# A fused RWKV, attention and expert layer: order of the first phase's steps, squares on ScalarE, X1 on VectorE, and the place of a transpose in attention

## Chip, cores and metric

The kernel runs on one core of a Trainium2 chip. The metric is the device time of one execution in microseconds. The engines work side by side, each through its own list of instructions in order: TensorE (PE), VectorE (DVE), ScalarE (ACT), GpSimd (POOL) and the queue that issues most DMAs (SyncE, SP). They meet only through semaphores: `then_inc` raises one when an instruction is done, `wait_ge` holds an engine's list until it has reached a count.

## What is computed

The input x is 2 x 2048 x 256 in float32. Two sublayers stand one behind the other, each as x + layernorm(f(layernorm(x))):

```python
# first sublayer (ln: layer norm over the channels)
xa = ln(x); xx = shift(xa)                    # shift by one token
k, v, r = ((xa*m + xx*(1-m)) @ W.T for m, W in ...)
out_t = (e1*aa + e2*v_t) / (e1*bb + e2)       # aa, bb, pp: states carried over the tokens
x = x + (sigmoid(r) * out) @ Wo.T
xc = ln(x); xk2, xr2 = mixes of xc and shift(xc)
kk = square(relu(xk2 @ ffn_Wk.T))
x = x + sigmoid(xr2 @ ffn_Wr.T) * (kk @ ffn_Wv.T)
# second sublayer: q, k, v; softmax attention with 16 heads of 16; Wo; then 8 experts, top 2
h1 = gelu(xt @ W1 + b1); ye = h1 @ W2 + b2
```

## The kernel before

The program has stages in a row: the first phase (`rwkv_phase`: the first sublayer, and the q, k and v products of the second), attention (`attention_phase`), routing and experts, and the combination. The change touches the first two.

**The first phase** handles 8 chunks of 256 tokens of both batches, 512 tokens side by side. It is written per engine as `step(i, par)`, called by `chunks` for i from -2 to 8, of which four steps are a hardware loop. Step i treats several chunks at a time: the channel mix of chunk i, the time mix (the scans) of i+1, the loads, norm and k, v, r products of i+2, and the final norm and q, k, v of i-1. Nothing else sets the order: an engine does what its `step` lists, and waits where a semaphore says so. In a step these things matter:

- VectorE: `x2 = sg * KV` (line 352, the tile `sig`, called the gate product here) when the channel mix of chunk i-1 is out of TensorE; statistics of the next x and of x2; `mix2` (290), which mixes xc for the channel mix in two halves, m = 0 for the product with `ffn_wk` and m = 1 for the one with `ffn_wr`; the normalise of x2 (281); `wkv_scan` (307 to 314: four scans of the running maximum pp, then z, the tile `k_over_max`); n1, the normalise of x for chunk i+2; statistics of X1 and n3, the normalised X1 of chunk i-1; `wkv_sums` and `wkv_output` (319 to 346: eight scans, a reciprocal, and last `rw`, which the profile names `num`); the rest of the q and k split (381); the residual x1 (385); `mix` (299); the normalise n2.
- POOL: x2 + x1; the reciprocal roots `rstd` (199 for n2 and x2, 204 with its two small products for x and X1); X1 = x2 + xres (240); the squares of the 8 hidden tiles, one by one (215); `input_term` (247); the third part of the q and k split, part2 (251).
- ScalarE: the copies out of PSUM (relu, 431; xa and xc, 421; hT, the turned n3, 508; the first parts of q and k, 518; v_aug, 522; part1, 531), the exponents and exponentials (437, 441), the sigmoid (499), the tiles h0 and h1 (445) and the products of `mix_tmp` and `mix2_tmp` (468, 458).
- TensorE: channel-mix-in (8 products of `ffn_wk`) with the gate product's `ffn_wr` behind it (both in `channel_mix_in`), the turn of n1, in `qkv` the turn of n3 and the q, k and v products, attention-out (`wo` on `rw`), channel-mix-out (`ffn_wv` on the squared hidden tiles), the turn of n2, and the three projections. "Turn" is a transpose by the identity (551).

q and k are handed on as three bf16 parts (`qk_parts`), v as `v_aug`. PSUM has eight banks, named by the constants in the diff. `mix2_tmp` writes into hidden tiles 0 to 3, so a relu into them waits for mix2.

**Attention** goes through 32 windows of 512 queries, each in 16 tiles of 128 keys (kt). In every tile TensorE computes four transposed score products (`scores`, h = 0 to 3, into a ring of three PSUM banks, each read by one exponential on ScalarE), the values product of the tile before (`values`), and two `job`s, which compute scores again for the row maxima of the next window (VectorE reduces them). Tile 13 (`TURN_KT`) of a window also turns those maxima: POOL splits them in bf16 parts, TensorE transposes them (`turn`, 825), ScalarE copies them (`turned`, 881), and SP stores them in four pieces as extra rows of `q_stack` (774), on which the next window waits. The turn takes a slot in the ring too, which `ring` and `turn_ring` count.

Of the kernel before, what the change touches and what calls it, by code (L numbers as in the profile page):

```python
# [17 lines left out]
CT = 256  # L18
# [18 lines left out]
def rwkv_phase(nc, x, vecs, w, out_scr):  # L37

# [5 lines left out]
    with ExitStack() as ctx:  # L44
# [64 lines left out]
        KV, R2, V, ATT, N1T, N2T, N3T = 0, 4, 0, 6, 6, 2, 0  # L109
# [31 lines left out]
        with nc.Block() as block:  # L141
# [44 lines left out]
            def _(pool):  # L186
# [24 lines left out]
                def squares(i, hs):  # L211
                    if exists(i):
                        for h in hs:
                            pool.wait_ge(S("relu"), 8 * i + h + 1)
                            pool.tensor_tensor(hid[:, h, :], hid[:, h, :], hid[:, h, :], ALU.mult).then_inc(
                                S("hid"), 1)

                def step(i, par):
# [14 lines left out]
                    if exists(i - 1):  # L233
                        rstd("3", i - 1)
                        pool.wait_ge(S("norm3"), i)
                        pool.wait_ge(S("x_res_loaded"), 32 * i)
                        wait(pool, S("X1_stored"), 32 * (i - 1))
                        wait(pool, S("h1"), i - 1)
                        wait(pool, S("n3"), i - 1)
# [8 lines left out]
                    if exists(i - 1):  # L248
                        for m in range(4):
                            pool.wait_ge(S("part1"), 4 * (i - 1) + m + 1)  # L250
                            pool.tensor_tensor(parts[:, m // 2, m % 2, 2, :], rest[:, m],
                                               parts[:, m // 2, m % 2, 1, :], ALU.subtract).then_inc(S("part2"), 1)
# [6 lines left out]
            def _(v):  # L259
# [25 lines left out]
                def mix2(i):  # L285
                    wait(v, S("r2"), i)
                    for m, name in enumerate(("cm_k", "cm_r")):
                        v.wait_ge(S("mix2_tmp"), 2 * i + m + 1)
                        for d in range(CH):
                            ins = v.scalar_tensor_tensor(mx2[:, m, d], xc[:, d, :, 1:CT + 1], col(name, d),  # L290
                                                         mt2[:, m, d], ALU.mult, ALU.add)
                        ins.then_inc(S("mixed2"), 1)
# [54 lines left out]

                def step(i, par):
                    if exists(i - 1):
                        v.wait_ge(S("sig"), i)  # L350
                        v.wait_ge(S("kv"), i)
                        v.tensor_tensor(x2[:], sg[:], tok(KV), ALU.mult).then_inc(S("kv_read"), 1)
                    if exists(i + 2):
                        v.wait_ge(S("x_loaded"), 32 * (i + 3))
                        stats_pair("0", xin)
                    if isinstance(i, int) and i == -2:
                        constants()
# [3 lines left out]
                    if exists(i):  # L361
                        mix2(i)
                    if exists(i - 1):
                        normalise("3", x2, x2, rs["3"], i - 1).then_inc(S("norm3"), 1)
                    if exists(i + 1):
                        wkv_scan(i + 1)
                    if exists(i + 2):
                        wait(v, S("n1T"), i + 2)
                        normalise("0", n1, xin, rs["0"][:, 1, :], i + 2).then_inc(S("n1"), 1)
                    if exists(i - 1):  # L370
                        v.wait_ge(S("X1"), i)
# [1329 lines left out]
```

## Time and profile before

Three runs took 2973.39 to 2974.51 us, 2973.83 in the median. The profiled execution took 2978.03 us, of which its span, on which all stretches below are, is 2976.4.

| stretch of the profiled execution | us | TensorE | VectorE | ScalarE | POOL |
|---|---|---|---|---|---|
| whole span | 2976.4 | 82% | 65% | 56% | 18% |
| first phase up to the first gate product (149.56) | 149.6 | 74.4 | 87.7 | 63.4 | 30.5 |
| one middle chunk (149.56 to 216.94) | 67.4 | 60.4 | 56.7 | 39.9 | 28.0 |
| five chunks, 149.56 to 487.08 | 337.5 | | | | |
| last gate product to the end of the phase (658.94) | 47.3 | 14.9 | 10.7 | 8.8 | 12.2 |
| attention (738.54 to 2078) | 1339.5 | 1296.1 | 1166.6 | 1129.2 | 43.9 |
| behind it | 898.4 | 615.9 | 267.2 | 226.7 | 228.6 |

Columns behind the length are the microseconds for which an engine was busy. A timeline row tells start, length, engine, line, operation, output and inputs, the number of instructions merged in it and, in brackets, how long the engine was idle before and what released it. A float32 product counts two matrix multiplies in the profile for each one in the program. The granted clock is TensorE's, as a share of 2.4 GHz.

### The profile page before, as it was taken

How to read it: one execution, taken by the hardware profiler on the slowest of the kernel's cores; microseconds unless marked ns; L12 is line 12 of the kernel's file. 1: busy time of each engine (PE TensorE's matmuls, PEld its weight loads, DVE VectorE, ACT ScalarE, POOL GpSimd, SP SyncE). 2: the span in 40 equal slices, each digit the busy share in tenths (PEclk: the TensorE clock that was granted, in tenths of full speed). 3: DMA queues.
4: the chain of work that ended last, by engine and by line, in shares of the span. 5: the costliest groups of instructions: out<-in, count | busy, mean ns of one | idle time of the engine just before them, and what ended most of it. 6: DMA issues, size and time to landing. Idle time of an engine off the chain costs nothing. (4 is left out here: it accounts for less than half of the span.)

```text
span 2976.4 us, 52988 instructions
## 1 busy us (share of the span) xinstructions
PE 2434.7 (82%) x20034; PEld 1260.8 (42%) x20035; DVE 1923.8 (65%) x2460; ACT 1680.6 (56%) x3348; POOL 524.0 (18%) x592
## 2 busy tenths in 40 slices
PE   3699998844999999999999999998570599999940
PEld 1455555520222222222222222222460499999940
DVE  5688887516898999999898999992341122222226
ACT  4465566310888888888888888887110234334410
POOL 1244343331000000000000000000005311111146
PEclk8899999975999999999999999999775799999975
DMA  2022221249203030300303030000755111111136
GB/s 85 8 64 64 78 63 57 64 103 307 33 16 59 9 62 9 56 18 22 48 16 58 9 62 9 23 9 9 201 148 189 56 36 37 35 35 37 37 95 202
DMA packets 151638, 188.00 MB, mean 63 GB/s; under 512 B 14400, under 2 KB 121920, under 8 KB 151328
## 3 DMA queue, kind: packets, MB, share of 16 engines
q1 hardware_dynamic: 139344, 150.97, 20.2%
q0 software_dynamic: 12112, 34.49, 3.4%
q8 instruction: 128, 2.10, 0.3%
q14 instruction: 54, 0.44, 0.0%
HBM read 111.61 MB, written 73.40 MB: 62 GB/s over the span
## 5 line engine op out<-in xcount | busy, mean ns | idle before, releaser
L908 DVE TENSOR_REDUCE part_max<-ps_scores 128x2 f32<-128x1024 f32 x1024 | 1205.2, 1221 | 172.7 <-PE ps_scores L816 146.5
L892 ACT ACTIVATE probs<-ps_scores_t 128x512 f32<-128x512 f32 x2048 | 1106.3, 595 | 213.8 <-PE ps_scores_t L833 154.5
L833 PE MATMUL ps_scores_t<-q_stack,k_stack 99*32 99x512 bf16 (+1 forms) x8192 | 636.4, 383 | 12.6 <-DMA q_stack<-neg_max_rows 6.3
L846 PE MATMUL ps_ctx<-probs,v_tiles 128*32 128x512 f32 x4096 | 537.1, 596 | 8.4 <-ACT probs L892 6.6
L816 PE MATMUL ps_scores<-k_stack,q_stack 64*128 64x512 bf16 x2048 | 376.3, 395 | 64.4 <-DMA q_stack<-scr_parts 43.1
L833 PEld LDWEIGHTS ps_scores_t<-q_stack,k_stack 99*32 99x32 bf16 (+1 forms) x8192 | 187.0, 96 | 467.4 <-ACT probs L892 285.5
L1424 ACT ACTIVATE xn<-e_xt,expert_vec 128x128 f32<-128x128 f32 x142 | 57.3, 453 | 417.7 <-PE e_xt L1376 417.7
L1386 PEld LDWEIGHTS e_up<-xn 128*128 128x128 f32 x2272 | 266.4, 193 | 6.1 <-DVE xn L1459 1.4
L1386 PE MATMUL e_up<-xn 128*128 128x128 f32 x2272 | 267.0, 276 | 2.0 <-DVE xn L1459 1.0
L816 PEld LDWEIGHTS ps_scores<-k_stack,q_stack 64*128 64x128 bf16 x2048 | 93.1, 93 | 398.9 <-issue 241.6
L1398 PE MATMUL e_down<-expert_w,xn 128*128 x1136 | 256.8, 379 | 0.0
L1465 DVE TENSOR_TENSOR xn<-e_down,expert_b 128x256 f32<-128x256 f32 x71 | 30.1, 424 | 339.8 <-PE e_down L1398 339.8
L1398 PEld LDWEIGHTS e_down<-expert_w,xn 128*128 128x128 f32 x1136 | 210.4, 190 | 25.7
L947 POOL TENSOR_TENSOR neg_max_parts<-neg_max,neg_max_parts 128x16 bf16<-128x16 f32 x32 | 6.7, 208 | 981.0 <-DVE neg_max L914 981.0
L1367 POOL DMA_DIRECT2D scr_y_slots<-xn x71 | 83.5, 1175 | 439.1 <-DVE xn L1465 439.1
L846 PEld LDWEIGHTS ps_ctx<-probs,v_tiles 128*32 128x32 f32 x4096 | 94.4, 107 | 147.5 <-ACT probs L892 109.9
L1435 ACT ACTIVATE xn<-e_up,xn 128x128 f32<-128x128 f32 x568 | 154.4, 393 | 2.9 <-PE e_up L1386 2.9
L564 PE MATMUL ps<-mixed,ffn_wk 128*128 128x512 f32 x256 | 116.5, 606 | 13.5 <-ACT hidden L431 7.0
L558 PE MATMUL ps<-ffn_wv,hidden 128*128 128x256 f32 x512 | 111.9, 379 | 1.2 <-ACT v_aug L522 1.2
L1116 PE MATMUL r_ps<-r_wo,r_ctx 128*128 128x256 f32 x256 | 71.7, 451 | 46.9 <-DVE r_ctx L1180 46.9
L1376 PE MATMUL e_xt<-xn 128*128 128x128 f32 x142 | 27.4, 275 | 100.5 <-DMA xn<-scr_x_slots 100.5
L1458 DVE COPY xn<-expert_b 128x8 f32 x71 | 13.3, 188 | 145.1 <-issue 134.8
(201 smaller groups left out, 2251.8 us busy)
## 6 DMA issues: line engine op xcount, KB each, us to landing
expert_w<-in_W SPq DMA_DIRECT2D x16, 1024.0 KB, 14.1
scr_parts<-qk_parts SPq DMA_DIRECT2D x16, 768.0 KB, 6.4
k_stack<-scr_parts SPq DMA_DIRECT2D x96, 128.0 KB, 10.1
q_stack<-scr_parts SPq DMA_DIRECT2D x96, 128.0 KB, 10.6
scr_x_slots<-expert_zero_row SPq DMA_DIRECT2D x1, 9088.0 KB, 38.1
xn<-scr_x_slots SPq DMA_DIRECT2D x71, 128.0 KB, 2.0
scr_y_slots<-xn POOLq DMA_DIRECT2D x71, 128.0 KB, 2.8
scr_v_aug<-v_aug SPq DMA_DIRECT2D x16, 512.0 KB, 3.5
```

The costliest lines, as they stand in the source:

```text
L558: ins = pe.matmul(tok(bank)[:, q, :], lhs(k, q), rhs[:, k, :], start=(k == 0), stop=(k == n - 1))
L564: ins = pe.matmul(ps[:, bank, :], wt[:, d, o * P:(o + 1) * P], rhs(d), start=(d == 0), stop=(d == CH - 1))
L816: ins = pe.matmul(psM[:, n % 2, i, :], qst[lead(h), par, h, QW * qc + P * a:QW * qc + P * a + P], kst[lead(h), par, h, QW * c:QW * c + QW] ...
L833: ins = pe.matmul(psS[c:c + COLS, n % 3, :], kst[all_rows(h), par, h, kt * P + c:kt * P + c + COLS], qst[all_rows(h), par, h, QW * qc:QW * ...
L846: ins = pe.matmul(psC[32 * h:32 * h + 32, :], vt[:, kt, 32 * h:32 * h + 32], pb[kt % 2][:, h, :], start=(kt == 0), stop=(kt == KT - 1))
L892: act.activation(pb[kt % 2][:, h, :], psS[:, ring(w, kt, h) % 3, :], ACT.Exp, scale=DH ** -0.5).then_inc(S("ring_read"), 1)
L908: v.tensor_reduce(pmx[:, 2 * p:2 * p + 2, a, c], psM[:, n % 2], AX.X, ALU.max).then_inc(S("max_read"), 1)
L1116: ins = pe.matmul(tok[b][:, q, :], cx[b][:, g, q * P:(q + 1) * P], wo[:, g, :], start=(g == 0), stop=(g == GROUPS - 1))
L1367: pool.dma_start(yout[j], y[:]).then_inc(S("y_stored"), 16)
L1386: ins = pe.matmul(psU[par][:, f, :], own[par][:, d, f * P:(f + 1) * P], xT[:, d, :], start=(d == 0), stop=(d == CH - 1))
L1398: ins = pe.matmul(psD[par][:, 0:C], hT[par][:, f, :], w2[:, f, e, :], start=(f == 0), stop=(f == FT - 1))
L1435: ins = act.activation(hT[par][:, f, :], psU[par][:, f, :], ACT.Gelu_apprx_tanh, bias=bias[par][:, f:f + 1])
```

## The change

In the first phase:

- Squares: POOL's eight go; ScalarE squares all eight hidden tiles in one instruction, behind the sigmoid and xa.
- X1 = x2 + xres moves from POOL to VectorE, straight behind the normalise of x2 (`norm_x2`). Its drains replace the semaphore `norm3`.
- n3 is turned by TensorE between channel-mix-in and the gate product, into banks 6 and 7 (was 0 and 1); n1 is turned into banks 0 and 1, behind the gate product. ScalarE copies hT ahead of the sigmoid. In `values` and elsewhere the waits follow the new banks.
- VectorE: only the first half of mix2 stands ahead of the scans; x2's normalise, X1 and the second half behind them; X1's statistics ahead of n1.
- Beginning (`first`): ScalarE waits only for the first constants; n1 of chunk 0 is normalised ahead of the constants, n2 ahead of `mix`; the projections of chunk 1 stand before the attention-out of chunk 0. End (`last`): channel-mix-out of chunk 7 goes ahead of q, k and v of chunk 6, and the last copies have a new order.

In attention the turn, its copy and its slot in the ring move from behind score product h = 1 of tile 13 to behind h = 3.

```diff
-        KV, R2, V, ATT, N1T, N2T, N3T = 0, 4, 0, 6, 6, 2, 0
+        KV, R2, V, ATT, N1T, N2T, N3T = 0, 4, 0, 6, 0, 2, 6
...
                     if exists(i - 1):
                         rstd("3", i - 1)
-                        pool.tensor_tensor(X1[:], x2[:], xres[:], ALU.add).then_inc(S("X1"), 1)
-                    squares(i, range(0, 3))
+                    if isinstance(i, int) and i == N:
+                        split(N - 2)
                     if exists(i - 1):
                         rstd_pair("4", i - 1)
-                    squares(i, range(3, 8))
...
+                def norm_x2(i):
+                    normalise("3", x2, x2, rs["3"], i)
+                    v.drain()
+                    v.wait_ge(S("x_res_loaded"), 32 * i + 32)
+                    wait(v, S("X1_stored"), 32 * i)
+                    wait(v, S("h1"), i)
+                    v.tensor_tensor(X1[:], x2[:], xres[:], ALU.add).then_inc(S("X1"), 1)
+                    v.drain()
...
+                def last():
+                    channel_mix_out(N - 1)
+                    v.wait_ge(S("x2"), N)
+                    stats("3", x2)
+                    norm_x2(N - 1)
+                    split(N - 2)
+                    stats_pair("4", X1)
+                    norm_n3(N - 1)
+                    split(N - 1)
...
-                            if h == 0:
+                            if h == 2:
                                 act.wait_ge(S("mixed2"), 2 * i + 2)
...
                     relus(i, range(7, 8))
+                    turned_n3(i - 1)
+                    act.wait_ge(S("r2"), i + 1)
+                    wait(act, S("X1"), i)
+                    act.activation(sg[:], tok(R2), ACT.Sigmoid).then_inc(S("sig"), 1)
+                    x_normed(i + 2, par)
+                    act.drain()
+                    act.activation(hid[:], hid[:], ACT.Square).then_inc(S("hid"), 1)
...
+                def values(i):
+                    if exists(i + 3):
+                        pe.wait_ge(S("xa"), i + 4)
...
                 def channel_mix_out(i):
-                    pe.wait_ge(S("hid"), 8 * i + 8)
-                    wait(pe, S("v_aug"), i)
+                    pe.wait_ge(S("hid"), i + 1)
+                    if exists(i + 1):
+                        wait(pe, S("v_aug"), i)
...
+                    channel_mix_in(i)
+                    if exists(i - 1):
+                        turn_n3(i - 1)
+                    channel_mix_gate(i)
                     if exists(i + 2):
                         turn_n1(i + 2)
...
                     if exists(i - 1):
-                        qkv(i - 1)
-                    if exists(i + 1):
-                        attention_out(i + 1)
-                    if exists(i):
-                        channel_mix_out(i)
+                        qk(i - 1)
+                        values(i - 1)
+                    attention_out(i + 1)
+                    channel_mix_out(i)
...
-            return 1 + 4 * (KT * w + kt) + h + w + (w + 1 < NWIN and (kt > TURN_KT or kt == TURN_KT and h >= 2))
+            return 1 + 4 * (KT * w + kt) + h + w + (w + 1 < NWIN and kt > TURN_KT)
...
                         scores(w, kt, 1)
-                        if kt == TURN_KT and w + 1 < NWIN:
-                            turn(w + 1)
                         if w + kt > 0:
                             values(KT * w + kt - 1)
                         scores(w, kt, 2)
                         scores(w, kt, 3)
+                        if kt == TURN_KT and w + 1 < NWIN:
+                            turn(w + 1)
                         for n in jobs_at(w, kt):
                             job(n)
```

How the instructions now stand on the engines is shown at three places. First VectorE in the loop of the first phase, from x2's normalise (`sig<-sig`) to n3 (`n<-X_tile`); `k_over_max` ends the scans. Before:

```order
L281 TENSOR_SCALAR sig<-sig,mean_var,rstd 128x256 x4
L306 ISA
L307 COPY scan<-scan 128x12
L311 SCALAR_TENSOR_TENSOR scan<-decay_rows,scan,k 128x256 x4
L314 TENSOR_TENSOR k_over_max<-k,scan 128x1024
L34 REGISTER_ALU
L281 TENSOR_SCALAR n<-x_in,mean_var,rstd 128x256 x4
L262 BN_STATS stats<-X_tile 128x6 x4
L265 BN_AGGR mean_var<-stats 128x2 x4
L274 TENSOR_SCALAR rstd<-mean_var 128x4
L275 TENSOR_SCALAR rstd<-mean_var 128x4
L281 TENSOR_SCALAR n<-X_tile,mean_var,rstd 128x256 x4
```

After:

```order
L272 TENSOR_SCALAR sig<-sig,mean_var,rstd 128x256 x4
L347 ISA
L350 TENSOR_TENSOR X_tile<-sig,x_res 128x1024
L279 REGISTER_ALU
L281 SCALAR_TENSOR_TENSOR mixed<-xc,vec,hidden 128x512 x2
L253 BN_STATS stats<-X_tile 128x6 x4
L256 BN_AGGR mean_var<-stats 128x2 x4
L265 TENSOR_SCALAR rstd<-mean_var 128x4
L266 TENSOR_SCALAR rstd<-mean_var 128x4
L34 REGISTER_ALU
L272 TENSOR_SCALAR n<-x_in,mean_var,rstd 128x256 x4
L272 TENSOR_SCALAR n<-X_tile,mean_var,rstd 128x256 x4
```

x2's normalise moved from ahead of the scans to behind `k_over_max`, with X1 and half of mix2 (`mixed<-xc`) behind it, and n1's normalise (`n<-x_in`) from ahead of X1's statistics to behind them.

TensorE in the loop, from the end of channel-mix-in to attention-out (`att_wo`); `ps<-ident,n` are turns. Before:

```order
L558 MATMUL ps<-ffn_wr,mixed 128x256 x8
L585 REGISTER_ALU
L551 MATMUL ps<-ident,n 128x128 x8
L592 REGISTER_ALU
L551 MATMUL ps<-ident,n 128x128 x8
L598 REGISTER_ALU
L564 MATMUL ps<-hT,q_w 128x512 x4
L600 REGISTER_ALU
L564 MATMUL ps<-hT,k_w 128x512 x4
L558 MATMUL ps<-v_w,hT 128x256 x8
L558 MATMUL ps<-att_wo,num 128x256 x8
```

After:

```order
L664 MATMUL ps<-ident,n 128x128 x8
L691 REGISTER_ALU
L693 ISA
L671 MATMUL ps<-ffn_wr,mixed 128x256 x8
L700 REGISTER_ALU
L702 REGISTER_ALU
L664 MATMUL ps<-ident,n 128x128 x8
L718 REGISTER_ALU
L677 MATMUL ps<-hT,q_w 128x512 x4
L677 MATMUL ps<-hT,k_w 128x512 x4
L671 MATMUL ps<-v_w,hT 128x256 x8
L671 MATMUL ps<-att_wo,num 128x256 x8
```

The turn of n3 moved from behind the gate product (`ffn_wr`) and n1's turn to ahead of both.

TensorE in attention, tile 13 of a window; `ps_ctx` is the values product, `ps_scores<-` a job. Before:

```order
L833 MATMUL ps_scores_t<-q_stack,k_stack 32x512 x8
L825 MATMUL ps_scores_t<-ident_bf,neg_max_parts 128x128
L846 MATMUL ps_ctx<-probs,v_tiles 32x512 x4
L833 MATMUL ps_scores_t<-q_stack,k_stack 32x512 x8
L816 MATMUL ps_scores<-k_stack,q_stack 128x512 x4
L833 MATMUL ps_scores_t<-q_stack,k_stack 32x512 x8
```

After:

```order
L983 MATMUL ps_scores_t<-q_stack,k_stack 32x512 x8
L996 MATMUL ps_ctx<-probs,v_tiles 32x512 x4
L983 MATMUL ps_scores_t<-q_stack,k_stack 32x512 x8
L975 MATMUL ps_scores_t<-ident_bf,neg_max_parts 128x128
L966 MATMUL ps_scores<-k_stack,q_stack 128x512 x4
L983 MATMUL ps_scores_t<-q_stack,k_stack 32x512 x8
```

The transpose of the maxima moved behind the values product and two more score products.

## Rows read from the trace of the kernel before

**Rows 1.** Table of stretches: start:end, length, busy time by engine, clock, DMA.
```profile
284.56:351.94 67.38, 61.18 (x210) 38.19 (x209) 56.67 (x93) 39.91 (x62) 28.49 (x23) 0.95 0.23 71
...
487.08:556.49 69.41, 59.53 (x202) 37.59 (x201) 48.34 (x73) 32.87 (x49) 25.51 (x20) 0.98 0.20 61
...
556.49:611.63 55.14, 45.74 (x160) 29.37 (x157) 15.21 (x36) 18.67 (x31) 20.97 (x18) 0.94 0.25 77
...
738.54:2078.00 1339.46, 1296.12 (x14287) 373.05 (x14287) 1166.57 (x1015) 1129.16 (x2110) 43.91 (x155) 1.00 0.17 30
```

**Rows 2.** Timeline of VectorE, one chunk: start, length, what, xcount [idle <-releaser].
```profile
284.56 1.22 DVE L352 TENSOR_TENSOR sig<-sig,ps 128x1024 f32<-128x1024 f32 x1 [5.04 <-PE ps L558]
...
294.76 5.45 DVE L311 TENSOR_TENSOR_SCAN scan<-decay_rows,scan,k 128x256 f32<-128x256 f32 x4
...
302.73 1.40 DVE L262 BATCH_NORM_STATS2 stats<-X_tile 128x6 f32<-128x256 f32 x4
...
308.43 2.83 DVE L281 TENSOR_SCALAR n<-X_tile,mean_var,rstd 128x256 f32<-128x256 f32 x4 [2.68 <-POOL rstd L204]
...
312.32 4.99 DVE L322 TENSOR_TENSOR_SCAN scan<-exps,scan 128x256 f32<-128x256 f32 x4
317.38 2.67 DVE L327 TENSOR_TENSOR_SCAN scan<-exps,scan,den 128x256 f32<-128x256 f32 x4
...
351.94 1.22 DVE L352 TENSOR_TENSOR sig<-sig,ps 128x1024 f32<-128x1024 f32 x1 [4.90 <-PE ps L558]
```

**Rows 3.** Timeline of TensorE, same chunk.
```profile
320.61 6.12 PE L564 MATMUL ps<-hT,q_w 128*128 128x512 f32 x8 [4.55 <-ACT hT L508]
...
334.30 3.72 PE L558 MATMUL ps<-att_wo,num 128*128 128x256 f32 x16 [0.68 <-DVE num L346]
```

**Rows 4.** Timeline of TensorE, the same chunk's channel mix.
```profile
295.46 8.75 PE L564 MATMUL ps<-mixed,ffn_wk 128*128 128x512 f32 x20
```

**Rows 5.** Timeline of POOL and VectorE: the X1 add, and a root at the start.
```profile
6.94 1.71 POOL L204 TENSOR_TENSOR rstd<-rstd,minus_half 128x8 f32<-128x8 f32 x1 [4.27 <-DVE rstd L275]
...
8.00 0.61 DVE L405 TENSOR_SCALAR decay_rows<-decay_rows,decay 128x256 f32<-128x256 f32 x2
...
294.66 2.35 POOL L240 TENSOR_TENSOR X_tile<-sig,x_res 128x1024 f32<-128x1024 f32 x1 [2.06 <-DVE sig L281]
```

**Rows 6.** Timeline of TensorE and VectorE, the last chunk.
```profile
563.76 16.01 PE L564 MATMUL ps<-mixed,ffn_wk 128*128 128x512 f32 x32 [6.51 <-DVE mixed L290]
...
622.37 1.41 DVE L262 BATCH_NORM_STATS2 stats<-X_tile 128x6 f32<-128x256 f32 x4 [2.45 <-POOL X_tile L240]
...
626.39 1.38 DVE L281 TENSOR_SCALAR n<-X_tile,mean_var,rstd 128x256 f32<-128x256 f32 x4 [1.84 <-POOL rstd L204]
```

**Rows 7.** Timeline of ScalarE, the chunk of rows 2.
```profile
301.55 1.33 ACT L437 ACTIVATE exps<-k_over_max,decay 128x512 f32<-128x512 f32 x2 [3.50 <-DVE k_over_max L314]
...
312.81 1.91 ACT L441 ACTIVATE exps<-exps 128x2048 f32<-128x2048 f32 x1
```

**Rows 8.** Timeline of VectorE, chunk 1: the product that ends in `rw`.
```profile
128.26 1.23 DVE L346 TENSOR_TENSOR num<-num,den 128x1024 f32<-128x1024 f32 x1
```

**Rows 9.** Timeline of TensorE and SP, end of a window of attention.
```profile
1025.19 0.62 PE L833 MATMUL ps_scores_t<-q_stack,k_stack 99*32 99x512 bf16 x8
1026.67 0.22 PE L825 MATMUL ps_scores_t<-ident_bf,neg_max_parts 128*128 128x128 bf16 x1 [0.86 <-POOL neg_max_parts L953]
...
1027.26 2.92 SPq L774 DMA_DIRECT2D q_stack<-neg_max_rows  x4
...
1028.78 0.62 PE L833 MATMUL ps_scores_t<-q_stack,k_stack 99*32 99x512 bf16 x8
...
1033.88 0.62 PE L833 MATMUL ps_scores_t<-q_stack,k_stack 99*32 99x512 bf16 x8
```

**Rows 10.** DMA issues: out<-in, queue, kind, count, KB each, us to landing.
```profile
xn<-scr_x_slots SPq DMA_DIRECT2D x71, 128.0 KB, 2.0
...
vec<-in_vecs SPq DMA_DIRECT2D x1, 15.0 KB, 3.1
```

More of the change, by code:

```diff
@@ L209, in rstd_pair, with split @@
                     pool.tensor_tensor(nb[n][:], nb[n][:], mone[:], ALU.mult).then_inc(S("shift" + n), 1)
-                def squares(i, hs):
-                    if exists(i):
[L213 to L216, printed above, removed]
+                def split(i):
+                    for m in range(4):
+                        pool.wait_ge(S("part1"), 4 * i + m + 1)
+                        pool.tensor_tensor(parts[:, m // 2, m % 2, 2, :], rest[:, m], parts[:, m // 2, m % 2, 1, :],
+                                           ALU.subtract).then_inc(S("part2"), 1)
                 def step(i, par):
@@ L247, in step @@
                         pool.tensor_tensor(ff[:, 1], ff[:, 1], vv_[:], ALU.mult).then_inc(S("input_term"), 1)
[L248 to L252, printed above, removed]
+                    if exists(i - 1) and not (isinstance(i, int) and i == N - 1):
+                        split(i - 1)
                     if exists(i + 1):
@@ L353, in step @@
                     if exists(i + 2):
[L354 to L357, printed above, removed]
+                        stats_x(i + 2)
                     if exists(i - 1):
@@ new lines, in part0, with part1 @@
+                def part0(i, m):
+                    if m == 0:
+                        wait(act, S("parts_stored"), 32 * i)
+                    act.wait_ge(S("qk"), 4 * i + m + 1)
+                    act.activation(parts[:, m // 2, m % 2, 0, :], ps[:, QK[m], :], ACT.Copy).then_inc(S("part0"), 1)
+                def part1(i):
+                    for m in range(4):
+                        act.wait_ge(S("rest"), 4 * i + m + 1)
+                        act.activation(parts[:, m // 2, m % 2, 1, :], rest[:, m], ACT.Copy).then_inc(S("part1"), 1)
@@ new lines, in last @@
+                def last():
+                    turned_n3(N - 1)
+                    for m in range(4):
+                        part0(N - 1, m)
+                    part1(N - 1)
+                    v_out(N - 1)
+                    h1_out(N - 1)
+                def step(i, par):
+                    if isinstance(i, int) and i < 0:
+                        if i == -1:
+                            first()
+                        return
+                    if isinstance(i, int) and i == N:
+                        last()
+                        return
@@ L524, in step @@
[L524 to L527 removed]
+                                h1_out(i - 1)
+                            part0(i - 1, m)
+                        v_out(i - 1)
+                    x_outer(i + 2, par)
                     if exists(i - 1):
[L529 to L532 removed]
+                        part1(i - 1)
```

259 lines of the change are left out of this document (165 added, 94 removed).

## The prediction

> **What bounds the kernel now.** I read the table of stretches first [rows 1]. Most of the 2976.4 us go to three stages: eight chunks of the first phase up to 659, attention from 738.5 to 2078, experts and combination behind it. The change touches the first two alone. The middle chunks of the first phase repeat every 67.4 us, with TensorE busy for 61.2 and VectorE for 56.7: neither is full, so something goes round in a ring. The VectorE timeline of one chunk [rows 2] shows it: the gate product `sig` starts at 284.56, is followed almost without idle time by 49.7 us of VectorE work up to `rw`; TensorE then starts the attention product (334.30, it had waited 0.68 for VectorE) and, behind it, the channel-mix product, whose end releases the next `sig` at 351.94. 49.7 + 17.7 = 67.4. A second chain is only 0.7 us shorter: TensorE stands 4.55 us before the q product, since hT comes late, and the first of these products then run slow: 6.12 us for eight [rows 3], while 20 of the same shape took 8.75 at full clock, 0.44 each, 3.5 for eight [rows 4]. The granted clock of this stretch is 0.95 [rows 1]: part of it ran at 1.2 instead of 2.4 GHz behind that wait. So removing one chain alone would bring under 1 us a chunk; the change works on both.
>
> **The VectorE chain, a middle chunk.** What POOL does makes VectorE wait: the four scans took 5.45 us from 294.76, with POOL's X1 add (2.35 us) beginning at 294.66, and the next four 4.99, at the time of POOL's squares; the four behind them, with POOL quiet, took 2.67 [rows 2, 5]. The terms:
> - X1 leaves POOL: scans 5.45 to 2.67, -2.8. It costs VectorE a 128x1024 add. The kernel's other adds of that shape take 1.2 (`sig` 1.22 [rows 2]); with two drains +1.4.
> - The squares leave POOL: second scans 4.99 to 2.67, -2.3; the n3 normalise 2.83 to the 1.38 that the same four instructions took at the end of the phase [rows 2, 6], -1.4.
> - From the start of X1's statistics to n3 are now 5.7 us (302.73 to 308.43), because the reciprocal root queues behind squares on POOL. With POOL free it is 4.02, as at the end (622.37 to 626.39) [rows 2, 6]: -1.7. The n1 normalise (1.3 in the chain, ahead of 302.73) now lies inside this wait, -1.3.
> - The second half of mix2 moves behind X1 but stays in the chain: 0.
> Sum -8.1: the ring would be 59.3 us.
>
> **The TensorE chain.** n3 is turned straight after the channel-mix-in product and its ScalarE copy precedes the sigmoid. By the durations it is there some 2 us before TensorE has done the gate product and n1's turn, so the 4.55 wait and the slow 2.6 go. What stays is TensorE's own work, 61.2 - 2.6 = 58.6. Of the two, VectorE's 59.3 is the longer; I take **59.5** for small waits, 7.9 to 8.0 less a chunk. TensorE will then stand about 1 us before the attention product.
>
> **What ScalarE has to carry.** One Square over 4096 elements a partition is new to it. The trace has 2048 in 1.91 us [rows 7]; twice that, 3.8, is my value, with no fixed part saved. ScalarE is busy for 39.9 of 67.4, but its order counts: Square stands behind sigmoid and xa, ends by these durations 25 to 26 us after the start of the channel mix, and its reader (the channel-mix-out product) starts at about 34.6, behind attention-out. Queued behind Square are the first copies of the q and k parts, then v_aug and part1; all of them end before mix needs them, with 4 to 5 us to spare before the next `sig`. So the cost is 0. If that cover were gone it would be at most 3.8 a chunk. Tighter are the exponentials. The second ended at 314.7, 19.3 after the channel mix began (295.46), with 3.5 of waiting for VectorE's `k_over_max` in it [rows 4, 7]; that wait goes, since the scans come earlier, so it is there at 15.8 and is needed at about 16.8. The first, by the same reckoning, is there at 9.3 and needed at 10.0. No table load is added, since the order shows two in a step as before.
>
> **Start.** n1 of chunk 0 no longer waits for POOL's fills, its products start some 8 us earlier, but that is lost again on ScalarE, which now serves chunk 1 before the exponents of chunk 0 (it reaches them at about 41 as before). Then it pays: n2 no longer waits behind mix (-2.3), and the products of chunk 1, which stood between n2's turn and the channel mix, are done before. The channel mix of chunk 0 starts at about 87, slow, as the one at 563.76 does (16.0 for 32, not 14.0) [rows 6]; the first exponential is there at about 98.2. In the ring, from the end of n3's normalise (311.2) to attention-out (334.3) are 23.1 us, less the stall of 2.3 20.8 [rows 2, 3]: `rw` of chunk 1 at 119.0. It ended at 129.5 [rows 8]: **-10.5**. Bounds -5 (ScalarE delays the exponentials) and -12.
>
> **Ring and end.** Five rings of 67.5: -40. The sixth was 69.4 [rows 1]; it has the same chain, 59.8 now, -9.6. The seventh was 55.1 [rows 1]: channel mix 7.3 after `sig` (556.49 to 563.76) and 16.0 long [rows 6], n3's turn 1.0, gate 3.5, sigmoid 1.0, Square 3.8 with TensorE idle, then the product, 14 and 2.3 for the slow start: 49.3, -5.8. (Before, q, k and v stood there; they now follow the product.) In the last step VectorE's rest of chunk 6 stands before the last statistics, and POOL's part2 of it before the last root: +2.6. part1 then runs without v_aug ahead of it and h1's store comes last, -1.1. First phase: -10.5 - 40 - 9.6 - 5.8 + 1.5 = **-64.4**.
>
> **Attention.** In the tile where the maxima are turned TensorE waits 0.86 for POOL's parts; this tile takes 3.59 us (1025.19 to 1028.78), the two behind it 2.55 each (to 1033.88) [rows 9]. The turn now stands behind the values product and two more score products, over a microsecond later, when the parts are there; the transpose itself stays (0.22 busy, and a ring slot whose ScalarE copy comes after that tile's last exponential). I expect 2.75, -0.85 for each of 31 turns: **-26**. The added wait: SP stores the rows after the copy, by the exponentials ahead of it 1.1 later, and the next window, which needs them, begins 0.85 earlier. The last of the four issues ended at 1030.2, 3.7 before the next window; that room falls to 1.75. Landing of these 3 KB isn't shown. A 128 KB load landed 2.0 after its issue began, the 15 KB one in the crowded start 3.1 [rows 10]; the last issue takes 0.7, so they would be there 1.3 to 2.4 after its end: between no wait and 0.65 a window. I take none, as the first row is of a quiet queue. Bounds 0 and -28.
>
> **Sum.** Profiled run 2978.0 (span 2976.4 and 1.6 around it), 4.2 over the median of 2973.8. -64.4 - 26 = -90.4: 2887.6, or 2883 against the median; I say **2884**.
>
> **The other ways.**
> A. POOL still blocks VectorE, now with its reciprocal roots. n1's normalise (1.38) lies beside the root of X1's variance and could not run until it ends, +1.2; the scans' first copy waits 0.6 for the root of x2. 1.8 in six rings: +11, 2895. For it: the stalls above are of this kind. Against: at 8.00 VectorE ran a tensor_scalar of 256 columns twice in 0.61 us, while a root of 1.71 had run on POOL since 6.94 [rows 5]. 0.13.
> The Trainium skill ("SBUF — State Buffer", "SBUF: two separate sides") has the port that VectorE and GpSimd share locked for the whole instruction, "the other fully blocks", also where a VectorE operation has two SBUF inputs. By that rule case A holds; the row at 8.00 speaks against it for so small an operand, the stalled scans for it.
> B. The rows of maxima land late, at 2.4 us and more after the issue's end, and give back what the turn saves: 2884 + 26 = 2910. Nothing in the trace shows a wait at a window's start, but room falls to half. 0.15.
> C. ScalarE becomes late: relus 1 and 2 now wait for mix2's second half, the exponentials have 0.7 to 1.1 of room. 4 us more in each of seven rings: 2884 + 28 = 2912. 0.12.
> D. Slower than before: the same late landing, but long. From 4.7 us after the issue's end (the room of 1.75, and 91/31 = 2.9 more) the windows lose all of the gain. For it: no row shows when these rows land; against: 128 KB took 2.0 [rows 10] and the queue holds four small ones. At 7 us: 2884 + 31 x 5.25, near 3045. 0.03.
> E. The change does not do what it says: hT is still late because n3's normalise waits, and only POOL's relief counts. Then the rings keep TensorE's 66.7 (-5 for six), and the start (-10.5) and the turn (-26) remain: near 2932. 0.03.
> My forecast has 0.54.
>
> **Chances.** A measurement tells about 0.2% (6 us) from no change. All but D are faster alone; B, C and E coming together leave 0.02 for the same and 0.01 more for slower: faster 0.94, same 0.02, slower 0.04. For the range: A, B and C reach 2912, with B and C partly together 2922; below, the lower bounds of TensorE's 58.6 and of the start give 10 less, and the turn 2: 2871.
>
> **What would show it.** Middle chunks 59 to 60 us from `sig` to `sig`; scans of 2.7 us, twice, and n3's normalise of 1.4; no wait before the q product, its clock whole and eight of them in 3.6; about 1 us before attention-out; Square 3.8 or a little less; the first `sig` near 139 and the phase's end near 595; a window of 40.85 instead of 41.7 with nothing ascribed to the stored rows at its start. Wrong it would be with VectorE waiting for `exps`, with n1 stretched beside a root (A), or TensorE waiting for q_stack (B, D).

## The result and the profile after

The changed kernel took 2889.06 us in the median (2885.61 to 2895.95), the one before 2974.17 on the same chip: a ratio of 0.9716 (0.9697 to 0.9736), 85 us less. On another occasion it was 2891.06 against 2976.32, 0.9713 (0.9699 to 0.9727). The profiled execution, of which all rows below are, took 2885.61 with a span of 2884.0; it was the quickest of its four, and that of before (2978.03) stood above its median, so the two traces differ by 92.4 where the medians differ by 85.1.

The time of the two traces by stage, by the starts of the gate product `sig` and the first load of attention. The last column is a second trace of the changed kernel:

| stretch | before | after | less | predicted | after, again |
|---|---|---|---|---|---|
| start to the first `sig` | 149.56 | 138.89 | 10.7 | 10.5 | 139.85 |
| five rings | 337.52 | 302.42 | 35.1 | 40 | 300.64 |
| sixth | 69.41 | 59.32 | 10.1 | 9.6 | 60.99 |
| seventh | 55.14 | 48.08 | 7.1 | 5.8 | 48.17 |
| last `sig` to the phase's end | 47.31 | 51.87 | -4.6 | -1.5 | 51.90 |
| from there to the reciprocal of the row sums behind attention | 1426.79 | 1397.72 | 29.1 | 26 | 1396.80 |
| behind that (unchanged code) | 890.67 | 885.70 | 5.0 | 0 | 891.05 |

The table of stretches of after: two middle rings, the seventh, the end of the first phase, attention. After the length stand the busy time and count of TensorE, its weight loads, VectorE, ScalarE and POOL, then the granted clock.

```profile
258.39:319.76 61.37, 59.30 (x207) 38.23 (x206) 50.59 (x94) 43.17 (x63) 16.25 (x14) 0.97 0.26 78
319.76:379.94 60.18, 58.34 (x213) 37.73 (x212) 50.27 (x93) 43.19 (x63) 16.34 (x14) 1.00 0.26 79
...
500.63:548.71 48.08, 36.76 (x128) 24.67 (x127) 11.86 (x34) 15.08 (x19) 5.86 (x5) 0.89 0.07 22
548.71:600.58 51.87, 25.36 (x72) 14.21 (x70) 15.33 (x37) 16.22 (x28) 14.34 (x13) 0.74 0.42 132
680.01:1991.20 1311.19, 1293.80 (x14287) 377.86 (x14287) 1167.03 (x1015) 1125.65 (x2110) 43.79 (x155) 1.00 0.17 30
```

After's rings come in three lengths, 59.3, 60.2 and 61.4. The granted clock separates only the longest: 0.97 for 1.00. The VectorE timeline of the ring that starts at 258.39 answers to [rows 2]:

```profile
258.39 1.22 DVE L342 TENSOR_TENSOR sig<-sig,ps 128x1024 f32<-128x1024 f32 x1 [5.39 <-PE ps L671]
265.98 2.68 DVE L302 TENSOR_TENSOR_SCAN scan<-decay_rows,scan,k 128x256 f32<-128x256 f32 x4
...
274.25 1.40 DVE L253 BATCH_NORM_STATS2 stats<-X_tile 128x6 f32<-128x256 f32 x4
...
276.32 1.38 DVE L272 TENSOR_SCALAR n<-x_in,mean_var,rstd 128x256 f32<-128x256 f32 x4
278.33 1.38 DVE L272 TENSOR_SCALAR n<-X_tile,mean_var,rstd 128x256 f32<-128x256 f32 x4 [0.63 <-POOL rstd L205]
...
280.77 2.67 DVE L313 TENSOR_TENSOR_SCAN scan<-exps,scan 128x256 f32<-128x256 f32 x4
...
299.15 1.23 DVE L337 TENSOR_TENSOR num<-num,den 128x1024 f32<-128x1024 f32 x1
```

Every scan takes 2.7, n3's normalise 1.38, and it starts 4.08 after X1's statistics. `rw` (`num` here) ends 42.0 after `sig`; before it was 49.7. TensorE in the same ring, beside [rows 3]:

```profile
282.67 1.04 PE L664 MATMUL ps<-ident,n 128*128 128x128 f32 x8
...
287.00 1.04 PE L664 MATMUL ps<-ident,n 128*128 128x128 f32 x8
287.88 3.60 PE L677 MATMUL ps<-hT,q_w 128*128 128x512 f32 x8
...
294.75 3.62 PE L671 MATMUL ps<-v_w,hT 128*128 128x256 f32 x16
300.43 5.41 PE L671 MATMUL ps<-att_wo,num 128*128 128x256 f32 x16 [2.07 <-DVE num L337]
```

The wait before q is gone, and q runs at full clock (3.60). But attention-out, now behind a wait of 2.07 for `rw` instead of the 1 I expected, took 5.41 here. It takes 3.72 in the ring behind. ScalarE: the second exponential ends 15.7 after the channel mix began at 268.94 (15.8 was the working), Square 25.1 after it:

```profile
282.70 1.92 ACT L491 ACTIVATE exps<-exps 128x2048 f32<-128x2048 f32 x1
290.46 3.62 ACT L637 ACTIVATE hidden<-hidden 128x4096 f32<-128x4096 f32 x1
```

### The profile page after: what moved, and what is told of

It is laid out like the page before. It is cut to its first block and busy times, and to the rows that moved or that the text cites. A ratio compares the mean times of both kernels' runs of the same rounds, so it can differ in the third digit from the quotient of the medians.

```text
span 2884.0 us, 52910 instructions
## 1 busy us (share of the span) xinstructions
PE 2418.1 (84%) x20034; PEld 1261.4 (44%) x20035; DVE 1890.5 (66%) x2468; ACT 1704.1 (59%) x3356; POOL 433.1 (15%) x520
## 5 line engine op out<-in xcount | busy, mean ns | idle before, releaser
L671 PEld LDWEIGHTS ps<-ffn_wv,hidden 128*128 128x128 f32 x512 | 98.2, 192 | 18.8 <-ACT hidden L637 5.2
```

The costliest lines, as they stand in the source:

```text
L671: ins = pe.matmul(tok(bank)[:, q, :], lhs(k, q), rhs[:, k, :], start=(k == 0), stop=(k == n - 1))
```

## The experiments

Each kernel's change is against the changed kernel, if nothing else is said. Times are medians, ratios are to the kernel before on the same chip. The stretches are those of the table above.

**The two parts alone.** turn_alone is the kernel before with

```diff
-                        if kt == TURN_KT and w + 1 < NWIN:
-                            turn(w + 1)
                         if w + kt > 0:
                             values(KT * w + kt - 1)
                         scores(w, kt, 2)
                         scores(w, kt, 3)
+                        if kt == TURN_KT and w + 1 < NWIN:
+                            turn(w + 1)
```

and its copy and ring slot; phase_alone is the rest.

> The kernel before with the attention part of the change alone. The trace of after shows windows 0.97 us shorter than before (40.73 for 41.70). If the two parts are independent, 31 windows give -30: 2944 us, first phase and stages behind attention as before. Rival: part of the 29 us gained in attention, or of the 6 us gained behind it, comes with the first phase's part (what it leaves in the queues); then this run stays above 2950.

> The kernel after with the turn of the maxima back at its old place. First phase as after (ending near 600), windows back at 41.7: 2889 + 30 = 2919 us, or 2915 by before's 2974.2 less the 58.4 of the first phase. Sum rule: the two parts alone should add up to the 85 us of both. If the 6 us behind attention belong to the first phase's part, it is 2910.

turn_alone took 2946.49 us (0.9901, 0.9884 to 0.9917), phase_alone 2920.49 (0.9813, 0.9797 to 0.983): 29.0 and 55.0 less, 84 together, where both made 85. Within the noise the two add up. The stretch with attention is 1396.05 in the one and 1426.96 in the other, 1397.72 in after and 1426.79 before: the 30 us belong to the turn alone. Behind it stand 889.91 and 888.67. Over all fourteen traces of the study that stretch, the same code, lies between 885.7 and 893.3, and after has the lowest: its 5 us are no effect of the change.

**The early turn of n3.** late_n3:

```diff
-                        turn_n3(i - 1)
                     channel_mix_gate(i)
                     if exists(i + 2):
                         turn_n1(i + 2)
+                    if exists(i - 1):
+                        turn_n3(i - 1)
...
-                    turned_n3(i - 1)
                     act.wait_ge(S("r2"), i + 1)
...
                     x_normed(i + 2, par)
+                    turned_n3(i - 1)
```

> After, with n3 turned by TensorE behind the gate product and n1's turn again, and hT copied behind sigmoid and xa: POOL's relief without the early turn. TensorE then waits some 2.2 us for hT before the q product (n3 itself is early now) and runs the first products slowly (2.6 more). After's rings leave TensorE 2 us of room before attention-out, so theory (VectorE's chain binds, TensorE has 2 us of room): 2.2 + 2.6 - 2 = +2.5 or so a ring, 63 us, 2907 in all; without the slow clock +0.5, 2893. Rival (the early turn is worth all that the TensorE chain gained): rings of 66 to 67, 2928.

2897.06 us (0.9731, 0.9715 to 0.9747). Its five rings took 307.0, 61.4 each, for 60.5 (60.1 in after's second trace): 0.9 a ring, less than I said and far from the rival's 66. TensorE in one of them, then the end of `rw` on VectorE:

```profile
293.92 5.35 PE L677 MATMUL ps<-hT,q_w 128*128 128x512 f32 x8 [2.46 <-ACT hT L559]
...
302.55 3.62 PE L671 MATMUL ps<-v_w,hT 128*128 128x256 f32 x16
306.00 3.62 PE L671 MATMUL ps<-att_wo,num 128*128 128x256 f32 x16
```

```profile
302.56 1.23 DVE L337 TENSOR_TENSOR num<-num,den 128x1024 f32<-128x1024 f32 x1
```

2.46 of waiting comes back, and here 1.75 of slow q, and eats the wait before attention-out, which then follows v at full clock. `rw` is as early as in after, and attention-out starts 0.8 to 2.5 behind it in the five rings: now TensorE is the bound, where in after it waits 1.4 to 2.1 for VectorE. Attention-out starts 1.7 later than in after on average, and 0.8 of that comes back behind it, since it runs at full clock in every ring. So the early turn is worth 0.9 a ring beside after, and 1.6 beside filler (59.8 a ring, below), where attention-out doesn't slow down either. That n3 is early in the first place is VectorE's doing.

**POOL's two loads on VectorE.** squares_pool has the eight squares on POOL, x1_pool the X1 add, both_pool both:

```diff
+                    squares(i, range(0, 3))
                     if exists(i - 1):
                         rstd_pair("4", i - 1)
+                    squares(i, range(3, 8))
...
-                    act.activation(hid[:], hid[:], ACT.Square).then_inc(S("hid"), 1)
```

```diff
+                        pool.tensor_tensor(X1[:], x2[:], xres[:], ALU.add).then_inc(S("X1"), 1)
...
-                    v.tensor_tensor(X1[:], x2[:], xres[:], ALU.add).then_inc(S("X1"), 1)
...
+                        v.wait_ge(S("X1"), i)
                         stats_pair("4", X1)
```

> After, with the eight squares and the X1 add back on POOL: the early turn and the new order without POOL's relief. By the prediction's VectorE terms (-8.1 for relief) the ring goes back to 66 to 67.5, though TensorE no longer waits before q: +6 a ring for seven rings, 2931 us. Rival (POOL costs VectorE little, and it was the early turn that shortened the ring): 2900 or less.

> After, with only the eight squares back on POOL (both_pool, which had X1 there too, took 66.9 us a ring for 60.5). By that run's rows the squares cost VectorE 2.25 in the second scans and 1.45 in n3's normalise, and hold up to 1.7 of the root of X1: 3.7 to 5.4 a ring, 64.2 to 66, and 1 more where attention-out runs at half clock. The last chunk is 6 shorter, as in both_pool, since TensorE doesn't wait for one long Square. 2889 + 6 x 4.5 - 6 = 2910. Rival: X1 was the larger part; then rings of 62 or less, 2895.

> After, with only the X1 add back on POOL. VectorE saves 1.23 and a drain, but waits for POOL's 2.35 to 2.6 with mix2's second half beside it, which that add stretches (3.51 for 1.40 in both_pool): 0.5 to 1.5 more a ring, so 61 to 62, 2889 + 6 = 2895. Rival: with POOL otherwise idle the move of X1 brought nothing or even cost: rings of 60.5 or less.

| | us | ratio | five rings, each | seventh |
|---|---|---|---|---|
| after, again | 2891.06 | 0.9713 (0.9699 to 0.9727) | 60.1 | 48.2 |
| x1_pool | 2895.88 | 0.9728 (0.9715 to 0.9741) | 61.5 | 48.7 |
| squares_pool | 2923.65 | 0.9819 (0.9805 to 0.9832) | 66.6 | 41.7 |
| both_pool | 2926.13 | 0.9833 (0.9816 to 0.9849) | 66.9 | 42.0 |

So of the two the squares are nearly all: 6.5 us a ring, X1 1.3, both 6.8. My number for squares_pool (64.2 to 66, 2910) was too low. The VectorE timeline of squares_pool, then its TensorE:

```profile
276.13 1.22 DVE L351 TENSOR_TENSOR sig<-sig,ps 128x1024 f32<-128x1024 f32 x1 [5.39 <-PE ps L678]
283.73 2.68 DVE L311 TENSOR_TENSOR_SCAN scan<-decay_rows,scan,k 128x256 f32<-128x256 f32 x4
290.66 1.93 DVE L290 SCALAR_TENSOR_TENSOR mixed<-xc,vec,hidden 128x512 f32<-128x512 f32 x2 [0.18 <-issue]
292.51 1.39 DVE L262 BATCH_NORM_STATS2 stats<-X_tile 128x6 f32<-128x256 f32 x4
...
296.59 2.83 DVE L281 TENSOR_SCALAR n<-X_tile,mean_var,rstd 128x256 f32<-128x256 f32 x4 [0.63 <-POOL rstd L205]
...
300.48 4.97 DVE L322 TENSOR_TENSOR_SCAN scan<-exps,scan 128x256 f32<-128x256 f32 x4
...
321.16 1.22 DVE L346 TENSOR_TENSOR num<-num,den 128x1024 f32<-128x1024 f32 x1
```

```profile
322.44 6.63 PE L678 MATMUL ps<-att_wo,num 128*128 128x256 f32 x16 [6.33 <-DVE num L346]
```

`rw` ends 46.25 after `sig`, 4.3 later than in after: 0.5 in mix2, 1.45 in n3, 2.3 in the scans. The other 2.2 us are TensorE's: having waited 6.33 it runs attention-out in 6.63 instead of 3.72 to 5.41. That part of the price I had put at 1. n3 waits no longer for the root than in after (0.63), so nothing of the price is the root queueing behind squares. In both_pool `rw` ends 46.9 after `sig`, in x1_pool 42.6. Before it was 49.7: the 2.8 between that and both_pool are the new order's, all in all. In it POOL's X1 add no longer lies beside the first scans (2.67 in both_pool, 5.45 in [rows 2]), also where the add is still on POOL. The first scans in x1_pool:

```profile
271.49 2.68 DVE L308 TENSOR_TENSOR_SCAN scan<-decay_rows,scan,k 128x256 f32<-128x256 f32 x4
```

Of these 2.8 only 0.6 reach the ring of both_pool (66.9 for 67.5): its TensorE, which has v done as early as in after, waits 6.5 to 6.9 for `rw`, and the way from attention-out to the next `sig` takes 19.1 to 20.6 instead of 17.6. VectorE's new order has no run of its own.

**Square's cover.** double_square:

```diff
+                    act.activation(hid[:], hid[:], ACT.Relu)
+                    act.drain()
                     act.activation(hid[:], hid[:], ACT.Square).then_inc(S("hid"), 1)
```

> After, with a second pass of ScalarE over the eight hidden tiles (a relu of what is already a relu, so the values stay) ahead of the Square: what an instruction of this size costs at this place. The prediction put the Square at 0, with 4 to 5 us of room behind it. If so, the middle rings stay at 60.5 (within 0.5) and only the last chunk, where TensorE waits for the Square with nothing else to do, takes 3.6 to 3.8 more: 2893 us. Rival (the room is smaller, since the copies of q and k, part1 and the tmp products all queue behind): up to 3.8 in each of seven rings, 2915.

2893.85 us (0.9728, 0.9712 to 0.9744). Five rings 303.2 for 302.4 (300.6 in after's second trace), the seventh 52.3 for 48.1: the cover was there where the prediction had it, but for one ring, and the last chunk pays. In the second ring (62.7 for 60.2) the load of the next x began at 192.8 for 189.4: in the queue it stands behind the store of the parts, whose part1 ScalarE makes behind Square. VectorE waited for it, and attention-out, after 2.71 of waiting, ran at half clock:

```profile
200.15 1.41 DVE L253 BATCH_NORM_STATS2 stats<-x_in 128x6 f32<-128x256 f32 x4 [0.89 <-DMA x_in<-in_x]
```

In the last chunk TensorE stands until Square ends, in after first, in double_square second:

```profile
533.11 15.50 PE L671 MATMUL ps<-ffn_wv,hidden 128*128 128x256 f32 x64 [4.81 <-ACT hidden L637]
```

```profile
539.57 15.60 PE L673 MATMUL ps<-ffn_wv,hidden 128*128 128x256 f32 x64 [8.49 <-ACT hidden L639]
```

In that chunk the squares on POOL, one behind each relu, are 6 us cheaper (seventh ring 41.7 and 42.0 in the runs above).

**When the rows of maxima land.** turn_14:

```diff
-TURN_KT = KT - AHEAD + 1
+TURN_KT = KT - AHEAD + 2
```

> After, with the turn of the maxima one key tile later (tile 14): the stores of the rows end 2.55 us later, by the durations 0.8 us into the next window instead of 1.75 ahead of it. That shows when the rows land, which was the open term of rivals B and D. If they land 2.0 us after the issue's end, a window waits 2.8: +87, 2976. If they land at 1.3 or less, +2.1 a window and less: 2954. If TensorE does not wait for them at all, 2889.

2959.26 us (0.9954, 0.994 to 0.9968); the stretch with attention grew by 69.4, 2.24 a window. SP's issues and then TensorE at a window's start, where the scores need the rows:

```profile
1026.21 2.95 SPq L924 DMA_DIRECT2D q_stack<-neg_max_rows  x4
```

```profile
1030.25 0.62 PE L983 MATMUL ps_scores_t<-q_stack,k_stack 99*32 99x512 bf16 x8 [1.79 <-DMA q_stack<-neg_max_rows]
```

The last issue ended at 1029.16, the waiting product began at 1030.25: the rows are there 1.1 us after the issue's end, less than the lower of my bounds (1.3). After's room of 1.75 thus holds with 0.65 to spare. The 21 waits from 941 to 1841 sum to 37.4, 1.8 a window; of the 2.24 the other 0.5 have no row. One tile further, and of the whole kernel's 85 us only 16 are left.

**The clock at attention-out.** filler puts four products into the idle banks ahead of it:

```diff
                         values(i - 1)
+                        keep_clock(2)
                     attention_out(i + 1)
...
+                def keep_clock(n):
+                    for r in range(n):
+                        for k in range(CH):
+                            pe.matmul(tok(ATT)[:, r % NQ, :], vw[:, k, 0:P], vw[:, k, :], start=(k == 0),
+                                      stop=(k == CH - 1))
```

> After, with four products (1.8 us) into the two idle banks between the v product and attention-out, so that TensorE does not stand still while it waits 2.07 us for VectorE. Theory (what the rings took over 59.3 is mostly attention-out and the first products behind it at half clock after that wait): no attention-out of 5.4, rings of 59.3 to 59.7, 4 us less in all: 2885. Rival (the clock falls for another reason, or the rings are longer for VectorE's sake): unchanged rings of 60.2 and 61.4 in turn, or longer ones where the filler delays attention-out.

```profile
300.01 1.89 PE L735 MATMUL ps<-v_w 128*128 128x256 f32 x8
302.24 3.72 PE L671 MATMUL ps<-att_wo,num 128*128 128x256 f32 x16 [0.34 <-DVE num L337]
```

No attention-out of the six took more than 3.72, and no ring 61.4: 59.4, 60.2, 59.7, 60.2, 59.7, 59.3. The five took 299.1 for after's 302.4 and 300.6. The two rings of 60.2 stayed, at a granted clock of 1.00, so their length isn't the clock's, and what makes it is open. In the whole it is 2886.57 us (0.9703, 0.9687 to 0.9719), which by itself can't be told from after's; the rows can.

**The end of the phase.** tail:

```diff
-                    split(N - 2)
                     stats_pair("4", X1)
+                    split(N - 2)
                     norm_n3(N - 1)
...
+                        rstd_pair("4", i - 1)
+                    if isinstance(i, int) and i == N:
+                        pool.wait_ge(S("n3"), N)
+                        split(N - 2)
...
                     turned_n3(N - 1)
+                    h1_out(N - 1)
                     for m in range(4):
```

> After, with another order in the last step: X1's statistics ahead of VectorE's rest of chunk 6, POOL's part2 of chunk 6 behind n3 instead of ahead of the last root, and ScalarE's h1 ahead of the q copies instead of last. Theory (the tail's +4.6 instead of +1.5 is POOL's part2, which stretches X1's variance to 1.16 us and holds the root, and the queue of h1 and v_aug stores ahead of the parts): from the last gate product to the end of the phase 46 us instead of 51.9, 2883 in all. Rival (the tail is bound by q, k and v at a slow clock): over 50.

2879.27 us (0.9678, 0.9662 to 0.9694), the end 44.8 for 51.9. In after POOL's part2 of chunk 6 began on the way to the last root: X1's variance took 1.16 instead of 0.17, and the root waited until 565.02. POOL, then VectorE:

```profile
560.58 4.49 POOL L215 TENSOR_TENSOR qk_parts<-rest,qk_parts 128x512 bf16<-128x512 f32 x4 [4.99 <-ACT qk_parts L572]
565.02 1.64 POOL L205 TENSOR_TENSOR rstd<-rstd,minus_half 128x8 f32<-128x8 f32 x1
```

```profile
562.83 1.16 DVE L265 TENSOR_SCALAR rstd<-mean_var 128x4 f32<-128x4 f32 x1
566.77 1.38 DVE L272 TENSOR_SCALAR n<-X_tile,mean_var,rstd 128x256 f32<-128x256 f32 x4 [2.71 <-POOL rstd L205]
```

In tail n3 is normalised 14.3 after the last `sig` instead of 18.1. The rest is the store of the parts: POOL's last part2 was done at 587.16 in after and the phase ended 13.4 later, in tail 9.9. The queue's list has h1 and v_aug ahead of the parts in both kernels, and after's ScalarE makes h1 last, so that the store of the parts began 2.8 after part2 was done, and its two issues then took 3.54. ScalarE's h1 and the queue in after:

```profile
585.85 2.06 ACT L495 ACTIVATE h_tile<-X_tile,minus_mean,rstd 128x256 f32<-128x256 f32 x4
```

```profile
587.94 0.89 SPq L171 DMA_DIRECT2D scr_h<-h_tile  x2
588.87 1.05 SPq L174 DMA_DIRECT2D scr_v_aug<-v_aug  x2
589.97 3.54 SPq L179 DMA_DIRECT2D scr_parts<-qk_parts  x2
```

In tail it began as soon as part2 was done:

```profile
583.87 2.83 SPq L179 DMA_DIRECT2D scr_parts<-qk_parts  x2
```

**Put together.** best has filler and tail, six groups of filler in the last step and POOL's squares in the last chunk alone; after_again is the changed kernel beside it.

```diff
+                    if isinstance(i, int) and i == N - 1:
+                        squares(i)
...
+                    keep_clock(6)
                     turn_n3(N - 1)
```

> The kernel after, unchanged, as the reference of this call: 2885.6 to 2896 before, 2889 in the median.

> After, with four things put together: the filler products ahead of attention-out (3.3 us over five rings in its own run), the new order of the last step (7.1 in its own run), six groups of filler products in the last step so that n3's turn and the q product don't run at half clock (up to 3.6: 6.5 for 3.6 and 1.97 for 1.04), and in the last chunk alone the squares on POOL, tile by tile behind the relus (6.1, from both_pool's last ring of 42.0 for 48.1). Sum -20: 2869 us. Rival: the filler delays n3's turn, or the clock stays low whatever runs: 2874.

best took 2873.97 us (0.9654, 0.9641 to 0.9668), after_again 2891.06: another 17 us, quicker than both kernels. The phase ends at 583.86 for 601.55. The seventh ring is 42.05, and in the last step q runs whole. But the end is 43.6, only 1.2 shorter than tail's. TensorE and ScalarE:

```profile
558.55 3.70 PE L687 MATMUL ps<-hT,q_w 128*128 128x512 f32 x8 [1.54 <-ACT hT L568]
```

```profile
567.68 2.06 ACT L576 ACTIVATE qk_parts<-ps 128x512 bf16<-128x512 f32 x4 [7.23 <-DMA scr_parts<-qk_parts]
```

The copies of q and k wait for the store of chunk 6's parts, which the new order begins later, and so they did already in tail (6.36 there): in both kernels they begin 27.5 after the last `sig`. That is the next wait in line. Of the 3.6 expected of the filler in this step nothing passes it; the 1.2 lie behind it, 0.3 up to the end of part2 and 0.9 in the store. The rival's 2874 came true as a number only: n3's turn waits 0.30 and the clock is whole.

## Why the prediction came out

It said 2884 and the median is 2889; of the ways it named, the forecast is the one that happened. Point by point:

- **VectorE's chain, -8.1 to 41.6: right in size.** 42.0 in the traces, from scans of 2.7, n3's 1.38 and 4.08 from X1's statistics to n3. Given back to POOL, squares and X1 cost this chain 4.9, and 2.8 are the order's. One term had the wrong cause: "X1 leaves POOL: scans 5.45 to 2.67". In x1_pool the add is on POOL and the scans take 2.68, as the new order alone keeps them apart; X1's own move is worth 0.6 on the chain.
- **The ring, 59.5: too short by 1.** This is the step that was mis-sized: "TensorE will then stand about 1 us before the attention product". It stood 1.4 to 2.1, because its own chain was shorter than 58.6: it had v done 40.0 after `sig` (298.37), and 40.0 and 17.7 are 57.7. The sum had no term for a slow attention-out behind this wait. It ran at half clock in two of the five rings (5.41 for 3.72), 0.7 a ring on average: the clock that the early turn gave back at q was in part lost again one wait later; filler shows it. `rw` came 0.4 later than summed, and 0.1 to 0.2 a ring are the rings of 60.2, where the way from attention-out to the next `sig` took 18.0 for 17.6, in filler too. Against these stand the 0.2 taken for small waits. Five rings 35.1 less instead of 40.
- **"So removing one chain alone would bring under 1 us a chunk": wrong for VectorE's.** Without the early turn 6 of the 7 us a ring stay (late_n3); without POOL's relief under 1 (both_pool). The two chains are not separate: n3 is VectorE's, and with it 5.4 earlier (21.3 after `sig` for 26.7) TensorE's chain is shorter too. The early turn's own part is 0.9 a ring.
- **ScalarE's cover: right**, from the second exponential (15.7 after the channel mix began) to Square, 3.62 for 3.8. By double_square the room is a little less than the prediction's 4 to 5: another 3.62 shows in one ring.
- **Start -10.5 and sixth ring -9.6: right** (-10.7; -10.1, -8.4 in the second trace). Neither has a run of its own; both are read from the stages of the trace. **Seventh -5.8:** -7.1. The terms listed for it add up to 48.9, not 49.3, and it took 48.1.
- **The tail, +1.5: wrong, +4.6.** "h1's store comes last, -1.1" had it the wrong way: the queue's list keeps h1's store ahead of that of the parts, so h1, made last, holds the parts back, by 2.8, and their issues then take 3.54 for 1.50 before. The root behind part2 was in the sum (+2.6, with VectorE's rest); that POOL's part2 also holds X1's variance was not, and n3 came 3.3 later than in before (18.1 after `sig` for 14.8).
- **Attention, -0.85 a window: -0.97** (period 40.73 for 41.70). The turned tile takes 2.70, as worked out (2.75). With no wait for the stored rows:

```profile
1001.74 0.62 PE L983 MATMUL ps_scores_t<-q_stack,k_stack 99*32 99x512 bf16 x8
...
1003.60 0.23 PE L975 MATMUL ps_scores_t<-ident_bf,neg_max_parts 128*128 128x128 bf16 x1
...
1004.44 0.62 PE L983 MATMUL ps_scores_t<-q_stack,k_stack 99*32 99x512 bf16 x8
```

The remaining 0.08 a window I can't put down to a row.

- **A (roots block VectorE)** fell: n1's four ran in 1.38 at 276.32, beside a root on POOL:

```profile
276.49 1.73 POOL L205 TENSOR_TENSOR rstd<-rstd,minus_half 128x8 f32<-128x8 f32 x1 [10.06 <-DVE rstd L266]
```

- **B and D** fell with 22 windows from 941 to 1841 that waited 0.3 us in all, and turn_14's 1.1. **C** fell with the exponentials on time. **E** would have been only a small loss, as late_n3 shows: its 66.7 a ring left out that n3 itself comes 5.4 earlier, half of it by VectorE's new order (24.0 after `sig` in both_pool) and half by POOL's relief.

The five rings and the tail gave 8 us less than the prediction said, attention and the other rings 5 more. That these partly cancel is luck, and the total is nearer than its terms.

## What to carry to other kernels

Read from the waiting engine's rows what a helper engine costs: POOL was busy for only 28 of 67 us and its squares were on no chain, yet giving them back to it cost 6.5 us a ring, 4.3 as VectorE's longer scans and normalise and 2.2 as TensorE's slow products behind the longer wait. After two chains are shortened, look at who waits next and whether it is TensorE, since its wait can be paid twice, as the wait and as slow products behind it; a few spare products into a free bank can be cheaper. Look also at what stands ahead of a store in the list of its queue before making anything last. A whole-tile instruction on an otherwise hidden engine was free in the middle of this pipeline and cost 6 us in its last chunk, where nothing covers it.

## What the hardware showed

- What waits for POOL, and for what: beside POOL's squares or adds, scans took 4.9 to 5.5 for 2.7, four normalises 2.83 for 1.38, mix2 3.51 for 1.41; statistics of X1 beside the squares 1.39 for 1.40 (both_pool, row below), and normalises beside a root 1.38. The Trainium skill ("SBUF — State Buffer", "SBUF: two separate sides") says that whichever of the two engines starts first gets the shared ports for the whole instruction, and "the other fully blocks". The stretched rows fit that; n1 beside the root doesn't, so that by these runs it is not every POOL instruction that holds VectorE up. VectorE's and POOL's rows of both_pool:

```profile
288.31 3.51 DVE L296 SCALAR_TENSOR_TENSOR mixed<-xc,vec,hidden 128x512 f32<-128x512 f32 x2
291.74 1.39 DVE L268 BATCH_NORM_STATS2 stats<-X_tile 128x6 f32<-128x256 f32 x4
294.67 1.37 DVE L287 TENSOR_SCALAR n<-x_in,mean_var,rstd 128x256 f32<-128x256 f32 x4
```

```profile
288.70 2.57 POOL L247 TENSOR_TENSOR X_tile<-sig,x_res 128x1024 f32<-128x1024 f32 x1 [5.13 <-DVE sig L287]
291.22 3.51 POOL L216 TENSOR_TENSOR hidden<-hidden 128x512 f32<-128x512 f32 x3
294.84 1.74 POOL L205 TENSOR_TENSOR rstd<-rstd,minus_half 128x8 f32<-128x8 f32 x1
```

- After waits of 2.07 and 2.09 attention-out took 5.41, after 1.35, 1.84, 1.86 and 2.22 it took 3.72; in after's second trace 3.72 after 2.08 and 5.41 after 2.21. Around 2 us it went either way, and what decides it is open. After 6.33 it took 6.63 (squares_pool).
- Square over 128x4096 in float32 took 3.62 on ScalarE, where 128x2048 of Exp took 1.91: nearly all of it goes with the size.
